# x read once into a ring of six, contexts padded to 384 rows in rings of three, w1 of an expert in three transfers

## The diff under test

In phase 1, x is loaded once into one tile that both the normalisation and the residual read, in a ring of six and three slots ahead; its load waits only for the residual of the batch six back. Both forms of the context have rings of three, the mask one of four, the stored tiles (x1, xn2, wd) rings of three. The host pads the context with zero rows to 384, so that the natural form has 128 partitions with one row of 6 KB each in memory order (before: 125 partitions, three rows of 2 KB each), and the transposed form 6,144 bytes in each partition (before: 6,000). The three extra columns of each row's probabilities are set to zero once. SyncE puts the loads and stores of a slot in another order; the filling of the tables and the constants come one slot later.

In phase 2, w1 of an expert comes in three transfers of 256 KB, each 2 KB in every partition, in place of one of 768 KB.

```diff
-M, MC = 375, 125
-MK = M // MC
+M, MK = 375, 3
+MC = 128
+MP = MK * MC
...
+W1_PARTS = 3
+W1_PART = DK * 2 * F // W1_PARTS
+XS, CTXS, MASKS, STORED = 6, 3, 4, 3
...
+    def on(self, ring):
+        return self.n % ring
+
+    def nth(self, ring):
+        return self.n // ring
...
-        x1 = two("x1", [T, D])
-        xn2 = two("xn2", [T, D])
-        wd = two("wd", [T, E])
+        x1 = [sb(f"x1_{i}", [T, D]) for i in range(STORED)]
+        xn2 = [sb(f"xn2_{i}", [T, D]) for i in range(STORED)]
+        wd = [sb(f"wd{i}", [T, E]) for i in range(STORED)]
...
-        xa = two1("x_for_norm", [T, D])
-        xr = two1("x_for_residual", [T, D])
-        ctxT_s = two1("ctxT_s", [P, DK, M])
-        ctx_s = two1("ctx_s", [MC, MK, D])
-        mask_s = two1("mask_s", [T, M], U8)
+        xa = [sb1(f"x_in{i}", [T, D]) for i in range(XS)]
+        ctxT_s = [sb1(f"ctxT_s{i}", [P, DK, MP]) for i in range(CTXS)]
+        ctx_s = [sb1(f"ctx_s{i}", [MC, MK, D]) for i in range(CTXS)]
+        mask_s = [sb1(f"mask_s{i}", [T, M], U8) for i in range(MASKS)]
...
-        pr = two1("probs", [T, M])
+        pr = two1("probs", [T, MP])
...
-            for n in range(-2, B + 5):
+            for n in range(-3, B + 5):
...
-            FILL_AT = 0
-            def load_early(b):
-                split_wait(sp, xn_s, b.n - 1)
-                sp.dma_start(xa[b.par][:], x[bass.ds(b.n, 1)].rearrange("a t d -> (a t) d")).then_inc(x_in[b.par], 16)
-                split_wait(sp, score_ps, b.n - 1)
-                sp.dma_start(ctxT_s[b.par][:], ctxT[bass.ds(b.n, 1)].rearrange("a p c m -> (a p) c m")).then_inc(ctxT_in[b.par], 16)
-                split_wait(sp, madd_s, b.n - 1)
-                sp.dma_start(mask_s[b.par][:], mask[bass.ds(b.n, 1)].broadcast_to([T, M])).then_inc(mask_in[b.par], 16)
-
-            def load_late(b):
-                split_wait(sp, read_ps, b.n - 1)
-                sp.dma_start(ctx_s[b.par][:], ctx[bass.ds(b.n, 1)].rearrange("a (c p) d -> (a p) c d", p=MC)).then_inc(ctx_in[b.par], 16)
-                split_wait(sp, c_resid, (b.n - 1) * RESID)
-                sp.dma_start(xr[b.par][:], x[bass.ds(b.n, 1)].rearrange("a t d -> (a t) d")).then_inc(xr_in[b.par], 16)
+            FILL_AT = 1
+            def load_x(b):
+                wait(sp, c_resid, (b.n - XS) * RESID + 1)
+                sp.dma_start(xa[b.on(XS)][:], x[b.n]).then_inc(x_in[b.on(XS)], 16)
+
+            def load_mask(b):
+                wait(sp, madd_s, b.n - MASKS + 1)
+                sp.dma_start(mask_s[b.on(MASKS)][:], mask[b.n:b.n + 1].broadcast_to([T, M])).then_inc(mask_in[b.on(MASKS)], 16)
+
+            def load_ctxT(b):
+                wait(sp, score_ps, b.n - CTXS + 1)
+                sp.dma_start(ctxT_s[b.on(CTXS)][:], ctxT[b.n]).then_inc(ctxT_in[b.on(CTXS)], 16)
+
+            def load_ctx(b):
+                wait(sp, read_ps, b.n - CTXS + 1)
+                sp.dma_start(ctx_s[b.on(CTXS)][:], ctx[b.n]).then_inc(ctx_in[b.on(CTXS)], 16)
 
             def store(b):
-                split_wait(sp, c_resid, b.n * RESID + 1)
-                sp.dma_start(out[bass.ds(b.n * T, T), :], x1[b.par][:]).then_inc(x1_out[b.par], 16)
+                sp.wait_ge(c_resid, b.n * RESID + 1)
+                sp.dma_start(out[b.n * T:(b.n + 1) * T, :], x1[b.on(STORED)][:]).then_inc(x1_out[b.on(STORED)], 16)
...
-                batches(s, (-2, load_early), (-1, load_late))
-                if s.n == -2:
+                batches(s, (-3, load_x), (-3, load_mask), (-2, load_ctxT), (-1, load_ctx))
+                if s.n == -1:
                     sp.dma_start(gw_s[:], gwT).then_inc(const_in, 16)
                     sp.dma_start(sim_s[:], sim).then_inc(const_in, 16)
                 if s.n == FILL_AT:
...
-                batches(s, (2, store_normed), (4, store_weights), (1, store))
+                batches(s, (2, store), (3, store_normed), (5, store_weights))
...
             def load_w1(u):
                 split_wait(sp, w1l_s, u.units_freed(RAW1))
-                sp.dma_start(raw1[u.on(RAW1)][:], w1[bass.ds(weights_of(u), 1)].rearrange("a p f -> (a p) f")
-                             ).then_inc(w1_in[u.on(RAW1)], 16)
+                e = weights_of(u)
+                for i in range(W1_PARTS):
+                    part = slice(i * W1_PART, (i + 1) * W1_PART)
+                    sp.dma_start(raw1[u.on(RAW1)][:, part], w1[bass.ds(e, 1), :, part].rearrange("a p f -> (a p) f")
+                                 ).then_inc(w1_in[u.on(RAW1)], 16)
...
+            for p in range(2):
+                nc.gpsimd.memset(pr[p][:, M:MP], 0.0).then_inc(const_pool, 1)
...
-                dve.wait_ge(x_in[b.par], (b.turn + 1) * 16)
+                dve.wait_ge(x_in[b.on(XS)], (b.nth(XS) + 1) * 16)
                 wait(dve, xn_s, b.n)
-                yield from ch.link(v.bn_stats(st_a[:], xa[b.par][:]))
+                yield from ch.link(v.bn_stats(st_a[:], xa[b.on(XS)][:]))
...
-                dve.wait_ge(xr_in[b.par], (b.turn + 1) * 16)
                 dve.wait_ge(read_ps, b.n + 1)
-                wait(dve, x1_out[b.par], b.turn * 16)
-                wait(dve, xn2_s, b.n - 1)
-                yield from ch.link(v.scalar_tensor_tensor(x1[b.par][:], bank[3][0:T, :], rval[:], xr[b.par][:], ALU.mult, ALU.add), tell=True, alone=True)
-                yield from ch.link(v.bn_stats(st_c[:], x1[b.par][:]))
+                wait(dve, x1_out[b.on(STORED)], b.nth(STORED) * 16)
+                wait(dve, xn2_s, b.n - STORED + 1)
+                yield from ch.link(v.scalar_tensor_tensor(x1[b.on(STORED)][:], bank[3][0:T, :], rval[:], xa[b.on(XS)][:], ALU.mult, ALU.add), tell=True, alone=True)
...
-                if s.n == -1:
+                if s.n == 0:
...
-                a.activation(pr[b.par][:], sc[b.par][:], ACT.Exp, bias=nmax[b.par][:],
+                a.activation(pr[b.par][:, 0:M], sc[b.par][:], ACT.Exp, bias=nmax[b.par][:],
...
-                act.wait_ge(w1_in[u.on(RAW1)], (u.turn(RAW1) + 1) * 16)
+                act.wait_ge(w1_in[u.on(RAW1)], (u.turn(RAW1) + 1) * 16 * W1_PARTS)
...
-                    mm = pe.matmul(bank[1][0:T, 0:M], xnT[b.par][:, c, :], ctxT_s[b.par][:, c, :],
+                    mm = pe.matmul(bank[1][0:T, 0:M], xnT[b.par][:, c, :], ctxT_s[b.on(CTXS)][:, c, 0:M],
...
-                    mm = pe.matmul(bank[3][0:T, :], pT[b.par][:, c, :], ctx_s[b.par][:, c, :],
+                    mm = pe.matmul(bank[3][0:T, :], pT[b.par][:, c, :], ctx_s[b.on(CTXS)][:, c, :],
...
-    ctx = np.asarray(ctx_2048)
-    ctxT = ctx.transpose(0, 2, 1).reshape(B, DK, P, M).transpose(0, 2, 1, 3)
+    ctx = np.pad(np.asarray(ctx_2048), ((0, 0), (0, MP - M), (0, 0)))
+    ctxT = ctx.transpose(0, 2, 1).reshape(B, DK, P, MP).transpose(0, 2, 1, 3)
+    ctx = ctx.reshape(B, MK, MC, D).transpose(0, 2, 1, 3)
```

More of the change, by code:

```diff
@@ L159, in sem, with sems @@
             return stack.enter_context(nc.semaphore(name))
+        def sems(name, n):
+            return [sem(f"{name}{i}") for i in range(n)]
         def sem2(name):
@@ L268, in program @@
         filled = sem("filled")
[L269 to L272, removed]
+        x_in = sems("x_in", XS); ctxT_in = sems("ctxT_in", CTXS); ctx_in = sems("ctx_in", CTXS)
+        mask_in = sems("mask_in", MASKS)
+        x1_out = sems("x1_out", STORED); xn2_out = sems("xn2_out", STORED); wd_out = sems("wd_out", STORED)
+        c_norm = sem("c_norm"); c_normed = sem("c_normed"); c_renorm = sem("c_renorm"); xn_s = sem("xn_s"); xn2_s = sem("xn2_s"); madd_s = sem("madd_s"); c_score = sem("c_score"); c_resid = sem("c_resid")
         c_top = sem("c_top"); c_place = sem("c_place"); c_slots = sem("c_slots")
@@ L412, in store @@
             def store(b):
-                split_wait(sp, c_resid, b.n * RESID + 1)
-                sp.dma_start(out[bass.ds(b.n * T, T), :], x1[b.par][:]).then_inc(x1_out[b.par], 16)
+                sp.wait_ge(c_resid, b.n * RESID + 1)
+                sp.dma_start(out[b.n * T:(b.n + 1) * T, :], x1[b.on(STORED)][:]).then_inc(x1_out[b.on(STORED)], 16)
             def store_normed(b):
-                split_wait(sp, xn2_s, b.n + 1)
-                sp.dma_start(normed[bass.ds(b.n * T, T), 0:D], xn2[b.par][:]).then_inc(xn2_out[b.par], 16)
+                sp.wait_ge(xn2_s, b.n + 1)
@@ L420, in store_weights @@
+                sp.dma_start(normed[b.n * T:(b.n + 1) * T, 0:D], xn2[b.on(STORED)][:]).then_inc(xn2_out[b.on(STORED)], 16)
             def store_weights(b):
-                split_wait(sp, c_place, b.n * PLACE + 1)
-                sp.dma_start(normed[bass.ds(b.n * T, T), D:ROW], wd[b.par][:]).then_inc(wd_out[b.par], 16)
+                sp.wait_ge(c_place, b.n * PLACE + 1)
+                sp.dma_start(normed[b.n * T:(b.n + 1) * T, D:ROW], wd[b.on(STORED)][:]).then_inc(wd_out[b.on(STORED)], 16)
@@ L510, in _ @@
             split_wait(sp, list_in[LAST.on(LISTS)], (overs + LAST.turn(LISTS) + 1) * 16)
-            split_wait(sp, w1_in[LAST.on(RAW1)], (overs + LAST.turn(RAW1) + 1) * 16)
```

(42 more changed lines are left out.)

## The program it belongs to

```python
# attention, per sequence b (x: 112 x 512, ctx: 375 x 512)
scores = layernorm(x) @ ctx.T / sqrt(512); scores[mask] = -1e30
x = x + softmax(scores) @ ctx                  # zero if nothing is valid
# experts, over all 1792 tokens
xn = layernorm(x)
probs = softmax(xn @ gate_weight.T)            # 64 experts
top_val, top_idx = top_k(probs, 8); top_val /= sum(top_val)
e = reroute(top_idx, similarity)               # ranks 5..8 only
gate, up = split(xn @ gate_up_proj[e].T)       # 192 each
x = x + sum_over_8(top_val * ((silu(gate) * up) @ down_proj[e].T))
```

## The kernel as it stood

| | before |
| --- | --- |
| measured, median of 3 | 919.23 us (916.5 to 919.47) |
| the profiled execution's own time | 911.9 us |
| its span | 910.2 us |
| mean granted TensorE clock | 0.87 |
| busy: PE, VectorE, ScalarE, GpSimd | 79%, 58%, 51%, 57% |
| moved by DMA | 199.41 MB, mean 219 GB/s |

### One profiled run, no edit

One profiled execution on the slowest core, in us unless ns is written; L12 is line 12 of the kernel. 1 busy time (PEld: TensorE's weight loads), 2 busy tenths in 40 slices (PEclk: granted clock), 3 DMA queues, 4 the chain that ended last, 5 costly groups with the idle time before them and its releaser, 6 DMA issues. The chain is left out here.

```text
span 910.2 us, 15023 instructions
## 1 busy us (share of the span) xinstructions
PE 723.3 (79%) x4264; PEld 587.0 (64%) x4264; DVE 531.8 (58%) x1291; ACT 461.1 (51%) x900; POOL 517.5 (57%) x512
## 2 busy tenths in 40 slices
PE   5578788887520899999999989998989989999710
PEld 2345455454310799898889878887778778878500
DVE  3344555546340567667667777767766777666510
ACT  3333333333100466776676766766676666666410
POOL 2004454544753558888878676667766676666510
PEclk9786767767555799999999999999999999999955
DMA  7867877777825789999999999999999999999537
GB/s 218 252 201 168 190 179 183 183 159 179 202 16 149 207 198 265 248 270 243 259 246 245 287 267 271 276 275 255 263 259 276 259 252 267 259 258 257 84 80 158
DMA packets 90931, 199.41 MB, mean 219 GB/s; under 512 B 25697, under 2 KB 25825, under 8 KB 90850
## 3 DMA queue, kind: packets, MB, share of 16 engines
q1 hardware_dynamic: 57202, 124.78, 48.3%
q0 software_dynamic: 33648, 73.68, 38.6%
HBM read 150.31 MB, written 51.77 MB: 222 GB/s over the span
## 5 line engine op out<-in xcount | busy, mean ns | idle before, releaser
L1195 PE MATMUL bank<-xh,w1h 128*128 128x256 f32 (+7 forms) x768 | 228.6, 298 | 7.9 <-DVE h L873 2.5
L1197 PE MATMUL bank<-xh,w1l 128*128 128x256 f32 (+7 forms) x768 | 221.0, 288 | 0.0
L1196 PE MATMUL bank<-xl,w1h 128*128 128x256 f32 (+7 forms) x768 | 220.9, 288 | 0.0
L569 POOL DMA_INDIRECT list_table<-token,slot x112 | 107.7, 961 | 162.3 <-DVE token L745 130.7
L586 POOL DMA_INDIRECT xg<-normed_tokens,list x145 | 154.9, 1068 | 64.0 <-issue 51.2
L1195 PEld LDWEIGHTS bank<-xh,w1h 128*128 128x128 f32 x768 | 147.3, 192 | 11.3 <-issue 10.2
L610 POOL DMA_INDIRECT out_rows<-ys,list x73 | 117.6, 1612 | 62.8 <-ACT ys L1019 46.4
L610 POOL DMA_INDIRECT second_sum<-ys,list x71 | 114.7, 1616 | 65.3 <-ACT ys L1019 42.8
L889 DVE TENSOR_TENSOR xl<-bank,xh 128x448 fp32r<-128x448 f32 (+3 forms) x145 | 84.2, 616 | 109.9 <-ACT xh L1027 95.0
L1196 PEld LDWEIGHTS bank<-xl,w1h 128*128 128x128 f32 x768 | 147.4, 192 | 0.1
L1197 PEld LDWEIGHTS bank<-xh,w1l 128*128 128x128 f32 x768 | 147.3, 192 | 0.0
(11 more groups left out here) (202 smaller groups left out, 1151.8 us busy)
## 6 DMA issues: line engine op xcount, KB each, us to landing
raw<-in_w SPq DMA_DIRECT2D x65, 768.0 KB
raw<-in_w2a SPq DMA_DIRECT2D x65, 256.0 KB
ctxT_s<-in_ctxT SPq DMA_DIRECT2D x16, 750.0 KB
ctx_s<-in_ctx SPq DMA_DIRECT2D x16, 750.0 KB
raw<-in_w2b SPq DMA_DIRECT2D x65, 128.0 KB
second_sum<-zeros SPq DMA_DIRECT2D x18, 256.0 KB
x_for_norm<-in_x SPq DMA_DIRECT2D x16, 224.0 KB
x_for_residual<-in_x SPq DMA_DIRECT2D x16, 224.0 KB
```

Source lines behind the costliest of these rows:

```text
L569: pool.indirect_dma_start(table, bass.IndirectOffsetOnAxis(ap=slot8[b.four][:, k:k + 1], axis=0), token[b.four][:, k:k + 1], None).then_in ...
L1195: pe.matmul(bank[m][:, 0:W], wh, mh, start=(c == 0), stop=False)
L1196: pe.matmul(bank[m][:, 0:W], wh, ml, start=False, stop=False)
L1197: mm = pe.matmul(bank[m][:, 0:W], wl, mh, start=False, stop=(c == DK - 1))
```

## Measured

New time over old: 0.9607, so faster.

| | before | changed |
| --- | --- | --- |
| median of 10 runs | 915.79 us (911.89 to 919.47) | 879.36 us (875.69 to 886.85) |
| ratio | | 0.9607, 95% interval 0.9575 to 0.9639 |
| span of the profiled execution | 910.2 us | 875.7 us |
| mean granted TensorE clock | 0.87 | 0.896 |
| first list of phase 2 loaded | 285.4 us | 252.9 us |

The kernel is 3.9% faster. Phase 1 gives 32.5 us of the profiled executions' 34.5, phase 2 gives 1.3.

A forecast was written before the change was run, and what follows sets the result against it. Phase 1 was taken as bound by its loads, through VectorE's wait for x, and phase 2 as near its PE and DMA limits. The sum was 919 - 45 + 5 = 879 us, between 848 and 906.

The forecast's parts named there:

- Bound by loads, through VectorE's wait for x: Phase 1: VectorE's statistics of the next batch wait for x, 50.6 us ended by its transfer and 24.5 us without named releaser.
- x issued late behind contexts and stores and read twice: Phase 1: x, issued at 134.31 us and read at 147.54, costs 3.96 us of waiting in a 14.5 us slot.
- the uneven 125 rows: Context loads: 128 equal rows spread more evenly than 125, helping phase 1 reach the needed bandwidth; no time of its own.
- Bandwidth to be had: Phase 1 needs 217 GB/s, does 177 over the first 300 us; phase 2 holds 259, so it can be had.
- A slot of 10.5 us: Phase 1: without the wait for x, a slot falls from 14.5 us by 4.0 to about 10.5 us.
- 45 us back in phase 1: Phase 1: of the 75 us of waits for x, about 45 us come back.
- The rest: Phase 1: the remainder of the 75 us of waits turns into waits for contexts or for GpSimd's entries.
- A loss of 5 us in phase 2 from w1's shorter rows: Phase 2: w1 in three transfers of 2 KB rows lets gathers in between but may move worse, costing 5 us.
- the feared 15.8: Phase 2: w1's 51 MB at 15.8 instead of 19.5 GB/s per engine would add 38 us of 16 full engines.
- The slower case, 937 us: w1 costs 38 us more, phase 1 wins only 20 as contexts become its wait: 937 us; chance of slower 0.12.

## Afterwards

### Why the total was right and two of its terms were not

The main cause of the 36 us is the padding of the natural context from 125 to 128 partitions: taken over alone, without the rings and the early loads, it made the kernel 0.9601 times as long (884.58 us, with the kernel before at 920.64 beside it; the whole change 0.9607). It also makes a partition's three rows of 2 KB one of 6 KB. With rows of 6 KB but 125 partitions the changed kernel took 903.28 us (0.9813) and a context still had five completions, so the rows are not what frees the engines; how much of the gain is theirs isn't shown.

Before, a context's transfer had five completions in place of 16, so 750 KB of each batch went through five DMA engines. A batch put 150 KB of context and 107 KB of everything else (1,715 KB over 16) on each of these five, 257 KB, and 107 KB on each of the others. At 13.9 us from batch to batch the five moved about 19 GB/s each, near the 19.5 that an engine's direct transfers moved in phase 2 while they were in flight, so by this estimate they were full, while the mean of 16 showed 0.7 to 0.8 in most slices. The trace bears it out: in stretches like 127.2 to 129.9 us the mean share of the 16 engines was 0.30 to 0.33, which is five, and over the first 250 us four to six packets were in flight 25% of the time, against 3% after the change. With 128 partitions each engine gets 142 KB (an estimate from the sizes in the page).

The Trainium skill, "DMA: Bandwidth & Descriptors", section "Why a DMA increments its semaphore by 16 and not by 1", states how many engines a direct transfer uses: the largest number up to 16 that divides the slowest dimension (of those longer than 1) of both its sides, and that the completions of the unused engines are posted at once. The trace agrees: 125 gives 5, with one event at 5.4 us, half a microsecond after the issue, and five at 18.4 to 18.9.

Step by step:

- **Bound by loads, through VectorE's wait for x: right.** VectorE stood 75.1 us in front of the read of x before, 4.0 us after the change.
- **The reason, x issued late behind contexts and stores and read twice: wrong.** x was late since a part of it lay on the five lagging engines: early in phase 1, transfers of 112 partitions ended on 11 engines and 6 to 8 us later on five. With padding alone, x issued as before and still read twice, the waits for x fell to 19.9 us. With the early, single load but 125 partitions the waits for x were gone as well, yet the kernel took 903.28 us (0.9813) and stood for stores and contexts on the five engines in place of x. The forecast had the uneven 125 rows in a half sentence, as something that would help the bandwidth.
- **Bandwidth to be had: right.** The first three slices rose from between 201 and 252 GB/s to between 261 and 335; in the next seven, with entries running, it was 107 to 215.
- **A slot of 10.5 us, and 45 us back in phase 1: mis-sized.** Phase 1 gave 32.5 us. (From 13.9 us a batch to 10.5 would be 51 us over fifteen steps; the forecast put 45 without a sum.) While no entries ran, batches (by the start of the maximum of their logits) came 7.4 and 8.2 us apart, faster than 10.5; from then on 13.0 us on average, against 13.9 before. So 22.7 us were won ahead of batch 2 and only 11.3 in the thirteen batches behind it. The rest went, as the forecast said in general, to GpSimd's entries of the tokens into the experts' lists, but not as a queue that is full, since entries ran in 139 of the 197 us from the first to the last: VectorE and ScalarE stood before results of TensorE until a row of entries was through (51.5 us before the maximum of the logits alone, in waits of up to 12.4). With one entry in seven (the others left out) the changed kernel's batches stayed 8.2 us apart and phase 2's first list was loaded at 171.2 us in place of 252.9. By single executions, the entries cost the kernel before 35 us and the changed one 82: what the padding freed, they took back in large part.
- **A loss of 5 us in phase 2 from w1's shorter rows: not there.** From the first to the last list phase 2 took 588.9 us before, 587.6 with three transfers and 588.1 with one again. The rows of 2 KB did lower the direct queue's rate, to 18.4 GB/s of an engine's time from 19.5 before (19.2 with one transfer again), not to the feared 15.8, and this showed nowhere in the time.

The two wrong terms nearly cancel: 45 less 5 was forecast, 32.5 and 1.3 came, and the times moved by 36 us. That 879 us was met to less than a microsecond is luck: the gain was about 4 us smaller than forecast, and the kernel before took 915.79 us over ten runs where the forecast had started from 919. The slower case, 937 us, fell with both: contexts did not become the wait, and the split did not cost.

### What to carry to other kernels

Look at the number of partitions of each direct transfer and at how its completions arrive: a mean of 0.7 over 16 DMA engines can be five full engines, and every other transfer with a share on these is late too. Before deepening rings for a load that is late, find out which of its parts is late. After one limit falls, ask which engine was hidden behind it: here the entries cost 35 us before the padding and 72 to 82 us with it.

### What the runs showed of the hardware

While GpSimd issues indirect transfers without a pause, updates of other engines' semaphores can come late. By the trace the logits of one batch were done on TensorE at 139.08 us, and the update that VectorE waited for came at 149.75; GpSimd's last entry of that row ended at 147.1, and the DMA engines moved next to nothing from 142 to 150 us. Three more updates of TensorE, whose instructions ended at 139.63, 140.24 and 147.15, came at 149.80, 149.85 and 149.95, one behind the other. Four of the changed kernel's five long waits of this kind before the maximum of the logits ended 1.0 to 2.7 us after a row of entries. It isn't TensorE alone: before the change an update of VectorE's own came 1.89 us after its instruction (164.19 to 166.08), just when one of GpSimd's entries ended (166.00). With one entry in seven no long wait of this kind was left. By which path the entries hold these updates back wasn't tried and stays open; the trace also misses part of the updates' records while entries run.
